# The first layer norm of the node stage: VectorE applies it, in place of ScalarE

## The chip, the core and the metric

The kernel runs on one core of a Trainium2 chip. The metric is the device time of the whole program in microseconds. The engines are named as the profile has them: PE is TensorE, DVE is VectorE, ACT is ScalarE, POOL is GpSimd, SP is SyncE. Each has its own queue of instructions, which it takes in order, and the queues meet only at semaphores. All synchronisation in this program is written out by hand: there is no scheduler and no automatic placing of waits.

## The reference, cut to what matters

Two graph layers run over 50,000 nodes of 128 features and 50,000 edges sorted by destination. The layer that this change touches ends in a dense part on each node:

```python
attn_out = out + x @ Wskip.T + bskip
h = _layernorm(x + attn_out, ln1_g, ln1_b)           # the first normalisation
f = leaky_relu(h @ W1.T + b1, 0.01) @ W2.T + b2
return _layernorm(h + f, ln2_g, ln2_b)               # the second
...
x = _layernorm(x + L0(x))                            # the third
h = relu(layernorm(x) * gamma + beta)                # the fourth, start of layer 1
xl, xr = h @ W_l + b_l, h @ W_r + b_r
```

The first normalisation computes (y - mean) / sqrt(var + 1e-5) for each node. Its scale `ln1_g` and shift `ln1_b` are applied later, after a transpose.

## The kernel before, in words

The program has four stages. The first (a) works on the edges of layer 0, the second (b, "the node stage") on the nodes, the third (c) on the edges of layer 1 and the fourth (d) on its result. Stages a, b and c go in 98 blocks of 512 rows, each block being a tile of 128 partitions by 4 lanes of 128 features (`W` = 512, `LANES` = 4).

The node stage is a software pipeline written by hand. Step `s` runs, on every engine, a piece of eight different blocks: `back(s, 1)` is the block that entered one step ago, `back(s, 7)` one that entered seven steps ago. `active(g)` says whether there is such a block. `b_step` exists once for each engine, and the order of the `if active(g)` parts in it is the order of that engine's queue. The first steps are written out, the middle ones are a hardware loop of 8 steps per turn, and the last ones are written out again.

Each of the four normalisations has a set of small tiles `b.ln[0]` to `b.ln[3]` (in the profile all are `b_ln_...`, and "ln0" below is the first). It is done in these parts:

- DVE: `statistics` (four BN_STATS, L658), `aggregate` (four BN_AGGR, L667) gives mean and variance in `mv`, `reciprocals` (L674) gives `rstd` from `sd`, `offsets` (L678) gives `nbias` = -mean x rstd.
- ACT: `root` (L685) gives `sd` = sqrt(var + eps), and `normalise` (L690) four ACTIVATEs of 128x128, one for each lane, as rstd x y + nbias. `rstd` and `nbias` are pointers to one number per partition.

For ln0 the input is `b.y`, made by DVE in L936 from the skip product in PSUM and the gathered attention sum; the output is `b.z`, which PE transposes (`turn`, L1426) in the step after, into bank 2. ACT brings it to `b.hT` (L1286), PE multiplies by `w1` (L1512), ACT (L1319) and DVE (L1012) apply the leaky relu, PE multiplies by `w2` (L1503, L1504), and DVE adds in L979. There is one `b.z` only, so that whoever writes it waits for `b.turned1` of the block before. DVE's L994 adds the biases of the layer-1 products, and L998 copies the squared norms. POOL gathers the next block's attention sums (L586, four indirect DMAs per step) and computes three additions or products of 128x512 (L597, L599, L601) after the second normalisation.

Semaphores of a normalisation: `moments`, `root`, `ready` (reciprocal and offset done, two per block) and `applied` (four per block).

Of the kernel before, what the change touches and what calls it, by code (L numbers as in the profile page):

```python
# [9 lines left out]
ALU = mybir.AluOpType  # L10
# [3 lines left out]
P = 128  # L14
LANES = 4
# [30 lines left out]
def back(blk, lag):  # L46
    return blk[0], blk[1] - lag, blk[2]


def parity(blk):  # L50
    return blk[1] % 2
# [7 lines left out]
def at(blk, size):  # L59
    return blk[0] * (2 * size) + blk[1] * size  # L60


def static(blk):
    return isinstance(blk[0], int)


def total(blk, per_block):

    return at(blk, per_block) + per_block


def part(blk, per_block, done):

    return at(blk, per_block) + done


def slot(blk, per_block):

    return blk[0] * per_block + (blk[1] // 2 + 1) * per_block


def since(blk, lag):

    return not static(blk) or blk[1] >= lag
# [23 lines left out]
def active(blk):  # L108
    return not static(blk) or 0 <= blk[1] < BLOCKS
# [7 lines left out]
def build(nc, t, out):  # L117
    ctx = ExitStack()
    with ctx:
        def sb(name, shape, dt=F32):  # L120
            return ctx.enter_context(nc.sbuf_tensor(name, shape, dt))
# [46 lines left out]
        epsc = sb("epsc", [P, 1])  # L168
# [151 lines left out]
        b = Phase()  # L320
# [336 lines left out]
            for j in range(LANES):  # L657
                eng.bn_stats(ln.stats[:, j, :], src[:, j * P:(j + 1) * P]).then_inc(ln.moments, 1)  # L658

        def aggregate(eng, ln, g):  # L660
            eng.wait_ge(ln.moments, part(g, 2 * LANES, LANES))
            if since(g, 1):
                eng.wait_ge(ln.root, total(back(g, 1), 1))
                eng.wait_ge(ln.ready, total(back(g, 1), 2))
            eng.sem_inc(ln.go, 1)
            for j in range(LANES):
                eng.bn_aggr(ln.mv[:, j, :], ln.stats[:, j, :]).then_inc(ln.moments, 1)  # L667
# [8 lines left out]
        def offsets(eng, ln, g):  # L676
            eng.wait_ge(ln.ready, part(g, 2, 1))
            eng.scalar_tensor_tensor(out=ln.nbias[:, :], in0=ln.mv[:, :, 0], scalar=-1.0, in1=ln.rstd[:, :],  # L678
                                     op0=ALU.mult, op1=ALU.mult).then_inc(ln.ready, 1)

        def root(eng, ln, g, eps=epsc):
            eng.wait_ge(ln.moments, total(g, 2 * LANES))
            if since(g, 1):
                eng.wait_ge(ln.ready, total(back(g, 1), 2))
            eng.activation(ln.sd[:, :], ln.mv[:, :, 1], ACT.Sqrt, bias=eps[:, 0:1]).then_inc(ln.root, 1)  # L685

        def normalise(eng, ln, src, dst, g):
            eng.wait_ge(ln.ready, total(g, 2))
            for j in range(LANES):
                eng.activation(dst[:, j * P:(j + 1) * P], src[:, j * P:(j + 1) * P], ACT.Identity,  # L690
                               bias=ln.nbias[:, j:j + 1], scale=ln.rstd[:, j:j + 1]).then_inc(ln.applied, 1)

        @block.vector
        def _(eng):
# [229 lines left out]
            def b_step(s):  # L924
                g = back(s, 4)
# [3 lines left out]
                g = back(s, 1)  # L929
# [7 lines left out]
                g = back(s, 4)  # L937
                if active(g):
                    aggregate(eng, b.ln[1], g)
                g = back(s, 1)  # L940
# [2 lines left out]
                    statistics(eng, b.ln[0], b.y[parity(g)], g)  # L943
                g = back(s, 1)
                if active(g):
                    aggregate(eng, b.ln[0], g)
                g = back(s, 6)
                if active(g):
                    eng.wait_ge(b.ln[2].applied, total(g, LANES))
# [1 line left out]
                g = back(s, 1)  # L951
                if active(g):
                    reciprocals(eng, b.ln[0], g)
                g = back(s, 1)
                if active(g):
                    offsets(eng, b.ln[0], g)
                g = back(s, 4)
                if active(g):
                    reciprocals(eng, b.ln[1], g)
                g = back(s, 6)  # L960
                if active(g):
                    aggregate(eng, b.ln[3], g)
                g = back(s, 5)
# [3 lines left out]
                g = back(s, 4)  # L967
                if active(g):
                    offsets(eng, b.ln[1], g)
                g = back(s, 5)  # L970
                if active(g):
                    aggregate(eng, b.ln[2], g)
                g = back(s, 3)
# [7 lines left out]
                g = back(s, 6)  # L981
                if active(g):
                    reciprocals(eng, b.ln[3], g)
                g = back(s, 5)
                if active(g):
                    reciprocals(eng, b.ln[2], g)
                g = back(s, 7)
# [7 lines left out]
                g = back(s, 7)  # L995
# [3 lines left out]
                g = back(s, 6)  # L999
                if active(g):  # L1000
                    offsets(eng, b.ln[3], g)
                g = back(s, 5)
                if active(g):
                    offsets(eng, b.ln[2], g)
                g = back(s, 2)
                if active(g):
                    for h in range(2):

                        eng.wait_ge(b.small_up, part(g, 2, h + 1))
                        if since(g, 1):  # L1010
                            eng.wait_ge(b.down, total(back(g, 1), 1))
                        eng.scalar_tensor_tensor(out=b.f[h], in0=bank[3 - h][:, :], scalar=cols[:, h:h + 1], in1=b.small[h],  # L1012
                                                 op0=ALU.add, op1=ALU.max).then_inc(b.act_up, 1)
            steps(eng, B_LAGS, b_step)
            wait_node_stores(eng)
            eng.memset(c.row[1], 0.0).then_inc(c.cleared, 1)
# [214 lines left out]
        def _(eng):  # L1231
# [43 lines left out]
            def b_step(s):  # L1275
                g = back(s, 4)
                if active(g):
                    root(eng, b.ln[1], g)
                g = back(s, 2)
                if active(g):  # L1280
                    k = parity(g)
                    eng.wait_ge(b.turned1, total(g, 1))
                    if since(g, 2):
                        eng.wait_ge(b.up, total(back(g, 2), 2))
                        eng.wait_ge(b.y2_ready, total(back(g, 2), 1))
                    eng.activation(b.hT[k], bank[2][:, :], ACT.Identity, bias=cols[:, 4:5], scale=cols[:, 3:4]).then_inc(b.h_ready, 1)  # L1286
                g = back(s, 1)
                if active(g):
                    root(eng, b.ln[0], g)
                g = back(s, 7)  # L1290
                if active(g):
                    eng.wait_ge(b.turned4, total(g, 1))
                    if since(g, 1):
                        eng.wait_ge(b.lr, total(back(g, 1), 2))
                    eng.activation(b.h1T, bank[6][:, :], ACT.Relu, bias=cols[:, 6:7], scale=cols[:, 5:6]).then_inc(b.h1_ready, 1)
                g = back(s, 7)
                if active(g):
                    eng.wait_ge(b.h1_ready, total(g, 1))
                    if since(g, 1):
                        eng.wait_ge(b.normed, total(back(g, 1), 1))  # L1300
                    eng.activation(b.sq, b.h1T, ACT.Square).then_inc(b.squared, 1)
                g = back(s, 1)
                if active(g):
                    if since(g, 1):
                        eng.wait_ge(b.turned1, total(back(g, 1), 1))
                    normalise(eng, b.ln[0], b.y[parity(g)], b.z, g)
                g = back(s, 5)
                if active(g):
                    root(eng, b.ln[2], g)
                g = back(s, 6)  # L1310
                if active(g):
                    root(eng, b.ln[3], g)
                g = back(s, 2)
                if active(g):
                    for h in range(2):
                        eng.wait_ge(b.up, part(g, 2, h + 1))
                        if since(g, 1):
                            eng.wait_ge(b.act_up, total(back(g, 1), 2))
                        eng.activation(b.small[h], bank[3 - h][:, :], ACT.Identity, bias=b1s[:, h:h + 1], scale=0.01).then_inc(b.small_up, 1)  # L1319
                g = back(s, 4)  # L1320
                if active(g):
                    if since(g, 1):
                        eng.wait_ge(b.y3_ready, total(back(g, 1), 3))
                    normalise(eng, b.ln[1], y2_bank[parity(g)], b.z2, g)
                g = back(s, 6)
                if active(g):
                    if since(g, 1):
                        eng.wait_ge(b.turned4, total(back(g, 1), 1))
                    normalise(eng, b.ln[3], b.x1[parity(g)], b.z4, g)
                g = back(s, 5)  # L1330
                if active(g):
                    k = parity(g)
                    if since(g, 2):
                        eng.wait_ge(b.x1_out[k], slot(back(g, 2), 16))
                        eng.wait_ge(b.ln[3].applied, total(back(g, 2), LANES))
                    normalise(eng, b.ln[2], b.y3[k], b.x1[k], g)
            steps(eng, B_LAGS, b_step)
            wait_node_stores(eng)

# [282 lines left out]
```

## Time and profile before

| | |
|---|---|
| median of three runs | 3930.5 us (3930.38 to 3936.56) |
| the profiled execution | 3933.56 us, its span 3931.8 us |
| granted TensorE clock, mean over the span | 0.777 |
| DVE busy | 3006.7 us, 76% |
| ACT busy | 2081.5 us, 53% |
| POOL busy | 2685.2 us, 68% |
| PE busy | 2081.7 us, 53% |

The shares are means over four stages with different limits. The node stage runs from about 1071 us to about 2105 us in the span; the others are not touched by the change.

### The profile page before, as it was taken

To read this page: it belongs to the slowest core of one execution; us is meant where nothing else is said; L and a number is where in the kernel's file an instruction comes from. 1 tells how busy PE (TensorE), PEld (TensorE's weight loads), DVE (VectorE), ACT (ScalarE), POOL (GpSimd) and SP (SyncE) were. 2 spreads that over 40 slices of the span, in tenths; PEclk is the share of its full clock that TensorE was granted. 3 is DMA by queue.
4 is the path that set the end of the run, shared out by engine and by line. 5 is a ranking of instruction groups with operands and counts; after the bars stand their busy time and mean duration, and the time that the engine had idled before them with its cause. 6 is when DMAs were issued, how large, how long until landed. Compare 5 with 4: busy or idle time off the path is not lost. (4 is left out here: it accounts for less than half of the span.)

```text
span 3931.8 us, 60778 instructions
## 1 busy us (share of the span) xinstructions
PE 2081.7 (53%) x9450; PEld 1453.6 (37%) x9450; DVE 3006.7 (76%) x12862; ACT 2081.5 (53%) x6720; POOL 2685.2 (68%) x2654
## 2 busy tenths in 40 slices
PE   5888888888689998999983000000000023444333
PEld 4777666777556666666662000000000011111111
DVE  5777777777689989999885888888888845666556
ACT  1233233232289999999994333333333325565555
POOL 5777777777477777777764777777777755555542
PEclk9999999999799999999995555555555556677666
DMA  3444444444345444454443444444444434445443
GB/s 91 135 135 140 136 135 140 132 139 139 113 129 162 154 153 156 152 160 154 153 145 102 124 127 130 124 125 132 125 131 124 126 98 137 133 152 156 146 131 120
DMA packets 264931, 530.23 MB, mean 135 GB/s; under 512 B 58029, under 2 KB 60529, under 8 KB 264577
## 3 DMA queue, kind: packets, MB, share of 16 engines
q1 hardware_dynamic: 189169, 370.96, 27.8%
q0 software_dynamic: 75408, 156.24, 15.6%
q14 instruction: 337, 2.76, 0.2%
q8 instruction: 17, 0.28, 0.0%
HBM read 318.76 MB, written 208.20 MB: 134 GB/s over the span
## 5 line engine op out<-in xcount | busy, mean ns | idle before, releaser
L646 POOL DMA_INDIRECT arena<-gat_d,a_lasti x392 | 388.9, 992 | 333.1 <-issue 329.7
L1544 PE MATMUL bank<-c_fixm,onesq 128*128 128x128 f32 x8 | 2.0, 437 | 1044.3 <-DVE c_fixt L1114 1044.3
L617 POOL DMA_INDIRECT arena<-xl_d,srcs x392 | 394.7, 1007 | 147.0 <-issue 119.3
L690 ACT ACTIVATE arena<-arena,b_ln_nbias,b_ln_rstd 128x128 f32<-128x128 f32 x1176 | 473.2, 492 | 17.9 <-DVE b_ln_nbias L678 17.9
L617 POOL DMA_INDIRECT arena<-xr_d,dsts x392 | 393.0, 1003 | 119.5 <-issue 78.0
L553 POOL DMA_INDIRECT arena<-in_x,srcs x392 | 375.0, 957 | 142.9 <-issue 142.3
L558 POOL DMA_INDIRECT arena<-in_x,dsts x392 | 386.4, 986 | 119.5 <-issue 100.3
L586 POOL DMA_INDIRECT arena<-agg_d,a_lasti x392 | 373.9, 954 | 119.3 <-issue 98.7
L1559 PE MATMUL bank<-arena,ident 128*128 128x512 f32 x196 | 170.5, 967 | 464.1 <-DVE arena L1181 464.1
L1544 PEld LDWEIGHTS bank<-c_fixm,onesq 128*128 128x128 f32 x8 | 1.8, 329 | 1044.4 <-issue 1044.4
L1426 PE MATMUL bank<-ident,arena 128*128 128x128 f32 x1568 | 263.6, 293 | 231.1 <-DMA arena<-in_x,srcs 156.3
L1358 ACT ACTIVATE arena<-arena,c_soft 128x32 f32<-128x32 f32 x1568 | 342.8, 306 | 3.2
L753 DVE CUSTOM_DVE_ANT_0 arena<-bank,arena 128x129 f32<-128x129 f32 x784 | 197.3, 289 | 190.6 <-PE bank L1446 169.7
L1254 ACT ACTIVATE arena<-bank,a_take 128x128 f32<-128x128 f32 x784 | 212.8, 383 | 227.9 <-DVE a_part L793 182.2
L1426 PEld LDWEIGHTS bank<-ident,arena 128*128 128x128 f32 x1568 | 178.3, 149 | 312.5 <-issue 198.6
L1350 ACT ACTIVATE c_soft<-c_gap 128x32 f32<-128x32 f32 x98 | 22.6, 230 | 471.7 <-DVE c_gap L1057 471.7
L1559 PEld LDWEIGHTS bank<-arena,ident 128*128 128x128 f32 x196 | 54.2, 305 | 555.7 <-DVE arena L1181 476.8
L658 DVE BATCH_NORM_STATS2 b_ln_stats<-arena 128x6 f32<-128x128 f32 x1176 | 248.0, 274 | 13.5 <-ACT arena L690 10.6
L1445 PE MATMUL bank<-keyx,arena 128*128 128x258 f32 x784 | 249.6, 401 | 2.0 <-DVE a_soft L753 2.0
L1446 PE MATMUL bank<-keye,arena 66*128 66x258 f32 x784 | 249.1, 400 | 0.0
L1449 PE MATMUL bank<-valx,arena 128*128 128x256 f32 x784 | 246.1, 396 | 0.0
L1450 PE MATMUL bank<-vale,arena 66*128 66x256 f32 x784 | 241.6, 390 | 0.0
(207 smaller groups left out, 6720.1 us busy)
## 6 DMA issues: line engine op xcount, KB each, us to landing
state_d<-arena SPq DMA_DIRECT2D x98, 520.0 KB
gat_d<-arena SPq DMA_DIRECT2D x98, 272.0 KB, 2.6
agg_d<-arena SPq DMA_DIRECT2D x98, 256.0 KB
arena<-in_xT SPq DMA_DIRECT2D x98, 256.0 KB
arena<-in_x SPq DMA_DIRECT2D x98, 256.0 KB
x_d<-arena SPq DMA_DIRECT2D x98, 256.0 KB
xl_d<-arena SPq DMA_DIRECT2D x98, 256.0 KB
xr_d<-arena SPq DMA_DIRECT2D x98, 256.0 KB
```

What stands on the lines that cost most here:

```text
L553: eng.indirect_dma_start(a.xs[ring(s, GATHERED)][:, j * P:(j + 1) * P], None, t["x"][:, :], bass.IndirectOffsetOnAxis(ap=srcs[:, at_col + ...
L558: eng.indirect_dma_start(a.xd[ring(s, GATHERED)][:, j * QCOL:j * QCOL + P], None, t["x"][:, :], bass.IndirectOffsetOnAxis(ap=dsts[:, at_co ...
L586: eng.indirect_dma_start(b.agg[k][:, j * P:(j + 1) * P], None, agg_d[:, :], bass.IndirectOffsetOnAxis(ap=a.lasti[:, at_col + j:at_col + j ...
L617: eng.indirect_dma_start(buf[ring(s, GATHERED)][:, j * P:(j + 1) * P], None, tab[:, :], bass.IndirectOffsetOnAxis(ap=col[:, at_col + j:at_ ...
L646: eng.indirect_dma_start(d.g[s % 3][:, j * GROW:(j + 1) * GROW], None, gat_d[:, :], bass.IndirectOffsetOnAxis(ap=a.lasti[:, n:n + 1].bitca ...
L658: eng.bn_stats(ln.stats[:, j, :], src[:, j * P:(j + 1) * P]).then_inc(ln.moments, 1)
L690: eng.activation(dst[:, j * P:(j + 1) * P], src[:, j * P:(j + 1) * P], ACT.Identity, bias=ln.nbias[:, j:j + 1], scale=ln.rstd[:, j:j + 1]) ...
L1358: eng.activation(c.pv[k][:, q], c.xl[ring(g, GATHERED)][:, q], ACT.Copy, scale=so[:, i:i + 1]).then_inc(c.weighted, 1)
L1426: mm = eng.transpose(dst[:, j * P:(j + 1) * P], src[:, j * P:(j + 1) * P], ident[:, :])
L1445: eng.matmul(bank[1 + j % 2][:, 0:H0 * QCOL], a.xsT[k][:, q], keyx[:, :], start=True, stop=False)
L1446: eng.matmul(bank[1 + j % 2][:, 0:H0 * QCOL], a.ext[k][:, q], keye[:, :], start=False, stop=True).then_inc(a.keys, 1)
L1449: eng.matmul(value_bank(g, j), a.xsT[k][:, q], valx[:, :], start=True, stop=False)
```

## The change

For ln0 alone, DVE applies the normalisation itself: four TENSOR_SCALARs of 128x128 per block that subtract the mean and multiply by `rstd`, both read as pointers to one number per partition. They stand where `offsets` stood, right behind the reciprocal. `offsets` and ACT's `normalise` of ln0 are left out, `ready` counts one per block instead of two, and the wait for `turned1` goes from ACT to DVE. The other three normalisations are as before.

```diff
-        def aggregate(eng, ln, g):
+        def aggregate(eng, ln, g, per_block=2):
             eng.wait_ge(ln.moments, part(g, 2 * LANES, LANES))
             if since(g, 1):
                 eng.wait_ge(ln.root, total(back(g, 1), 1))
-                eng.wait_ge(ln.ready, total(back(g, 1), 2))
+                eng.wait_ge(ln.ready, total(back(g, 1), per_block))
+                if per_block == 1:
+                    eng.wait_ge(ln.applied, total(back(g, 1), LANES))
...
-        def root(eng, ln, g, eps=epsc):
+        def root(eng, ln, g, eps=epsc, per_block=2):
             eng.wait_ge(ln.moments, total(g, 2 * LANES))
             if since(g, 1):
-                eng.wait_ge(ln.ready, total(back(g, 1), 2))
+                eng.wait_ge(ln.ready, total(back(g, 1), per_block))
...
# DVE's b_step
-                    aggregate(eng, b.ln[0], g)
+                    aggregate(eng, b.ln[0], g, 1)
...
-                    offsets(eng, b.ln[0], g)
+                    eng.wait_ge(b.ln[0].ready, total(g, 1))
+                    if since(g, 1):
+                        eng.wait_ge(b.turned1, total(back(g, 1), 1))
+                    for j in range(LANES):
+                        q = slice(j * P, (j + 1) * P)
+                        eng.tensor_scalar(b.z[:, q], b.y[parity(g)][:, q], b.ln[0].mv[:, j, 0:1], b.ln[0].rstd[:, j:j + 1],
+                                          ALU.subtract, ALU.mult).then_inc(b.ln[0].applied, 1)
...
# ACT's b_step
-                    root(eng, b.ln[0], g)
+                    root(eng, b.ln[0], g, per_block=1)
...
-                g = back(s, 1)
-                if active(g):
-                    if since(g, 1):
-                        eng.wait_ge(b.turned1, total(back(g, 1), 1))
-                    normalise(eng, b.ln[0], b.y[parity(g)], b.z, g)
```

How the queues change is seen in the instruction order of a step of the loop. On DVE, before, from the BN_STATS of ln3 to the reciprocal of ln1 (REGISTER_ALU computes the value for a wait; `x3` stands for three more of the same):

```order
L658 BN_STATS b_ln3_stats<-arena 128x6 [waits b_ln3_moments,b_ln2_applied]
L658 BN_STATS b_ln3_stats<-arena 128x6 x3
L672 REGISTER_ALU [waits b_ln0_applied]
L674 RECIPROCAL b_ln0_rstd<-b_ln0_sd 128x4 [waits b_ln0_root,b_ln0_moments]
L677 REGISTER_ALU
L678 SCALAR_TENSOR_TENSOR b_ln0_nbias<-b_ln0_mv,b_ln0_rstd 128x4 [waits b_ln0_ready]
L671 REGISTER_ALU
L672 REGISTER_ALU [waits b_ln1_applied]
L674 RECIPROCAL b_ln1_rstd<-b_ln1_sd 128x4 [waits b_ln1_root,b_ln1_moments]
```

The same stretch of DVE's queue with the change:

```order
L658 BN_STATS b_ln3_stats<-arena 128x6 [waits b_ln3_moments,b_ln2_applied]
L658 BN_STATS b_ln3_stats<-arena 128x6 x3
L674 REGISTER_ALU [waits b_ln0_applied]
L676 RECIPROCAL b_ln0_rstd<-b_ln0_sd 128x4 [waits b_ln0_root,b_ln0_moments]
L963 TENSOR_SCALAR arena<-arena,b_ln0_mv,b_ln0_rstd 128x128 [waits b_turned1,b_ln0_ready]
L963 TENSOR_SCALAR arena<-arena,b_ln0_mv,b_ln0_rstd 128x128 x3
L673 REGISTER_ALU
L674 REGISTER_ALU [waits b_ln1_applied]
L676 RECIPROCAL b_ln1_rstd<-b_ln1_sd 128x4 [waits b_ln1_root,b_ln1_moments]
```

The small SCALAR_TENSOR_TENSOR of ln0 is gone, and four TENSOR_SCALARs of 128x128 stand in its place, ahead of the reciprocal of ln1 and of all that follows in the step; the first of them carries the wait for `b_turned1`.

On ACT, before, from the root of ln0 to the roots of ln2 and ln3:

```order
L685 ACTIVATE b_ln0_sd<-b_ln0_mv,epsc 128x4 [waits b_ln0_ready,b_ln0_moments]
L1292 REGISTER_ALU
L1295 ACTIVATE arena<-bank6,cols 128x512 [waits b_lr,b_turned4]
L1301 ACTIVATE arena<-arena 128x512 [waits b_normed,b_h1_ready]
L688 REGISTER_ALU [waits b_turned1]
L690 ACTIVATE arena<-arena,b_ln0_nbias,b_ln0_rstd 128x128 [waits b_ln0_ready]
L690 ACTIVATE arena<-arena,b_ln0_nbias,b_ln0_rstd 128x128 x3
L685 ACTIVATE b_ln2_sd<-b_ln2_mv,epsc 128x4 [waits b_ln2_ready,b_ln2_moments]
L685 ACTIVATE b_ln3_sd<-b_ln3_mv,epsc 128x4 [waits b_ln3_ready,b_ln3_moments]
```

The same stretch of ACT's queue with the change:

```order
L687 ACTIVATE b_ln0_sd<-b_ln0_mv,epsc 128x4 [waits b_ln0_ready,b_ln0_moments]
L1300 REGISTER_ALU
L1303 ACTIVATE arena<-bank6,cols 128x512 [waits b_lr,b_turned4]
L1309 ACTIVATE arena<-arena 128x512 [waits b_normed,b_h1_ready]
L687 ACTIVATE b_ln2_sd<-b_ln2_mv,epsc 128x4 [waits b_ln2_ready,b_ln2_moments]
L687 ACTIVATE b_ln3_sd<-b_ln3_mv,epsc 128x4 [waits b_ln3_ready,b_ln3_moments]
```

The four ACTIVATEs of ln0 between L1301 and the root of ln2 are gone, and the root of ln2 stands right behind L1301 (now L1309).

## Rows read from the trace of the kernel before

**Rows 1.** The page, part 2: busy tenths in 40 equal slices of the span.
```profile
DVE  5777777777689989999885888888888845666556
ACT  1233233232289999999994333333333325565555
```

**Rows 2.** Windows: from:to, us, then busy us (x) of PE, PEld, DVE, ACT, POOL.
```profile
1100.00:2045.00 945.00, 849.11 (x4779) 582.66 (x4777) 856.85 (x4354) 918.00 (x2312) 701.92 (x649) 1.00 0.48 153
```

**Rows 3.** The source view of L936: ns min/median/max, first to last start.
```profile
L936 DVE TENSOR_TENSOR arena<-bank,arena x98: 672/676/692, 1071.2 to 2045.0; 128x512 f32<-128x512 f32 x98
```

**Rows 4.** Waits from 1100 to 2045 us: total us, times, longest.
```profile
ACT b_ln_sd L685 <- DVE b_ln_mv L667: 19.9, 37, 1.3
...
DVE b_ln_mv L667 <- DVE b_ln_stats L658: 29.1, 104, 0.6
...
DVE b_ln_stats L658 <- issue: 19.3, 21, 1.8
...
DVE b_ln_rstd L674 <- ACT b_ln_sd L685: 11.5, 53, 0.5
```

**Rows 5.** Timeline of ACT in one step: start us, us, instruction.
```profile
1506.90 0.31 ACT L685 ACTIVATE b_ln_sd<-b_ln_mv,epsc 128x4 f32<-128x4 f32 x1
...
1508.44 1.64 ACT L690 ACTIVATE arena<-arena,b_ln_nbias,b_ln_rstd 128x128 f32<-128x128 f32 x4
...
1509.99 0.47 ACT L685 ACTIVATE b_ln_sd<-b_ln_mv,epsc 128x4 f32<-128x4 f32 x2
```

**Rows 6.** Timeline of DVE in the same step; in brackets, idle before.
```profile
1504.46 0.68 DVE L936 TENSOR_TENSOR arena<-bank,arena 128x512 f32<-128x512 f32 x1
...
1507.46 0.16 DVE L674 RECIPROCAL b_ln_rstd<-b_ln_sd 128x4 f32<-128x4 f32 x1
...
1507.66 0.16 DVE L678 SCALAR_TENSOR_TENSOR b_ln_nbias<-b_ln_mv,b_ln_rstd 128x4 f32<-128x4 f32 x1
...
1507.77 0.18 DVE L674 RECIPROCAL b_ln_rstd<-b_ln_sd 128x4 f32<-128x4 f32 x1
...
1509.33 0.38 DVE L667 BATCH_NORM_AGGREGATE b_ln_mv<-b_ln_stats 128x2 f32<-128x6 f32 x4
...
1509.63 0.72 DVE L979 SCALAR_TENSOR_TENSOR arena<-bank,cols,arena 128x512 f32<-128x512 f32 x1
...
1510.58 0.31 DVE L674 RECIPROCAL b_ln_rstd<-b_ln_sd 128x4 f32<-128x4 f32 x2 [0.23 <-ACT b_ln_sd L685]
...
1514.43 0.68 DVE L936 TENSOR_TENSOR arena<-bank,arena 128x512 f32<-128x512 f32 x1
```

**Rows 7.** Timeline of DVE after the edge stage: two TENSOR_SCALARs with one pointer.
```profile
1053.18 0.28 DVE L884 TENSOR_SCALAR a_fixm<-ident,a_soft 128x128 f32<-128x128 f32 x1
1053.38 0.28 DVE L885 TENSOR_SCALAR a_fixt<-arena,a_soft 128x128 f32<-128x128 f32 x1
```

**Rows 8.** Groups by line and form: xcount | busy us, mean ns | idle before.
```profile
L1114 DVE COPY c_fixt<-arena 128x128 f32<-128x128 f32 x1 | 0.2, 220 | 0.0
...
L1243 ACT ACTIVATE arena<-bank 128x512 f32<-128x512 f32 x98 | 58.5, 597 | 165.5 <-PE bank L1426 164.0 <-issue 1.4
...
L1286 ACT ACTIVATE arena<-bank,cols 128x512 f32<-128x512 f32 x98 | 76.4, 779 | 2.8 <-PE bank L1426 2.8
...
L805 DVE TENSOR_SCALAR a_hot<-iota,which 128x128 f16<-128x128 f16 x392 | 98.2, 251 | 0.0
```

**Rows 9.** Timelines of POOL and PE, in the same step of the node stage.
```profile
1503.80 0.66 PE L1426 MATMUL bank<-ident,arena 128*128 128x128 f32 x4 [0.24 <-DVE arena L1012]
...
1507.16 0.98 POOL L586 DMA_INDIRECT arena<-agg_d,a_lasti  x1
```

**Rows 10.** Timeline in the attention stage: a POOL gather and a DVE copy.
```profile
2524.00 0.94 POOL L617 DMA_INDIRECT arena<-xl_d,srcs  x1 [0.30 <-issue]
...
2524.55 0.39 DVE L1079 COPY c_soft<-c_soft 128x8 f32<-128x8 f32 x1
```

**Rows 11.** The source view of L1079, columns as in rows 3.
```profile
L1079 DVE COPY c_soft<-c_soft x98: 175/345/396, 2132.8 to 3151.8; 128x8 f32<-128x8 f32 x98
```

## The prediction, made before the changed kernel was run

> **What bounds the kernel now.** First the page, in its 40 slices of some 98 us each. The change touches only the node stage, which begins at 1071 us [rows 3]: from there ACT's digit is 8 or 9 for ten slices, and DVE's is 8 or 9 in the same ones [rows 1]. Two engines are nearly full together, so the question is which of them the other waits for. Next the windows view, over the stretch in which the pipeline is full, 1100 to 2045 us: of 945 us ACT is busy 918.0, DVE 856.9, PE 849.1 and POOL 701.9 [rows 2]. The 98 blocks start at DVE's L936 between 1071.2 and 2045.0 us [rows 3], which is (2045.0 - 1071.2) / 97 = 10.04 us for a step, and 945 / 10.04 = 94 steps in that stretch. ACT is idle 27 us in it, 0.3 per step; DVE 88 us, 0.94 per step.
>
> The waits say what these idle times are. ACT's is mostly a wait for DVE: the root waits 19.9 us for the aggregate [rows 4]. Of DVE's 88 us, 29.1 are the aggregate waiting for DVE's own statistics (write, then read), 19.3 are BN_STATS waiting for nothing the profile shows but issue, up to 1.8 at once, and only 11.5 are a wait for ACT, in the pair of reciprocals of ln3 and ln2 [rows 4]. So ACT sets the pace by a hair, and DVE stands right behind: in the step shown, from L936 to L936, 1514.43 - 1504.46 = 9.97 us [rows 6], DVE waits 0.23 us for ACT. Take that away, and its own pace is 9.97 - 0.23 = 9.74 us. This is what the reader is to keep: a DVE that is idle 9% of the time has 0.2 us of slack in a step, since the rest of its idle time is its own latency.
>
> **What the change removes.** ACT loses four ACTIVATEs, from 1508.44 to the next start at 1509.99: 1.55 us a step [rows 5]. DVE loses the offset, from its start at 1507.66 to the next start at 1507.77: 0.11 us [rows 6]. Starts are what counts, since an instruction's reported time runs on while the next is already under way.
>
> **What it adds.** Four TENSOR_SCALARs, 128x128 float32, SBUF to SBUF, with two pointers each. No such instruction is in the trace. The nearest has one pointer: its reported time is 0.28 us, and the next one starts 1053.38 - 1053.18 = 0.20 us after it [rows 7]. That is the lower bound. What a second pointer costs must be bounded too. A DVE copy of the same shape without a pointer is reported at 0.220 us [rows 8], so the first pointer costs 0.06. On ACT, 128x512 from PSUM takes 0.597 us with no pointer and 0.779 with two [rows 8]: 0.18 for two, so the second is not free there. I take 0.06 for the second one on DVE too, so 0.26 us from start to start, and keep 0.20 as the other end.
>
> The sum for DVE is 4 x 0.26 - 0.11 = 0.93 us a step, and 4 x 0.20 - 0.11 = 0.69 at the lower end. The gap ahead of the first is that of the offset now, 1507.66 after 1507.46, as it too waits for the reciprocal [rows 6]. Nothing covers this time: everything DVE does later in the step stands behind it, among it the aggregate of ln2 at 1509.33, for which ACT's root waits, and L979 at 1509.63, for which PE waits.
>
> **What the step then looks like.** ACT passes L1301, finds the root of ln2 next, and that needs the aggregate, now 0.93 us later. The 1.55 us saved on ACT turn into a wait at this root. From 1509.99 to the end of the next step's root of ln0 ACT works in one piece; by the same step that is 9.97 - (1509.99 - 1506.90) + 0.31 = 7.19 us [rows 5, 6]. With the aggregate over at 1509.33 + 0.38 + 0.93 = 1510.64 and a lag of 0.12 us, ACT has that root done at 1517.95; DVE comes to its reciprocal at 1507.46 + 9.74 + 0.93 = 1518.13. ACT is in time by some 0.2 us, so the loop through ACT doesn't bind, though it is close. PE's turn of z ends at 1503.80 + 0.66 = 1504.46, and DVE's new wait for it comes at 1507.66 [rows 6, 9]: 3.2 us of room, no cost. PE turns z one step after it is written, and z is ready sooner than before: no cost and no gain. No DMA is moved.
>
> DVE also gets something back, its wait for ACT. Before, ACT began the two roots at 1509.99, because it was still normalising; the aggregate was over at 1509.71. Now it begins 0.12 after the aggregate, takes 0.47, and DVE goes on 0.12 later, 0.71 after the aggregate, against L979's end at 0.64 after it (1509.63 + 0.72 - 1509.71). 0.07 of 0.23 stays, so 11.5 x 0.16 / 0.23 = 8 us come back; the 94 - 53 = 41 steps that had no such wait gain one of 0.07, 3 us. I take 5 us back.
>
> The sum: 94 x 0.93 = 87, less 5, is 82 us. In the first steps, before 1100 us, the pipeline fills, and I count nothing. Against the profiled execution, a span of 3931.8 becomes 3931.8 + 82 = 4013.8; its own time of 3933.6 lies 3 us above the median of the runs, so for the median I say 3930.5 + 82 = 4012.5, or **4013 us**, 2.1% slower.
>
> **The rivals.**
> *The second pointer is free.* Then 94 x 0.69 - 5 = 60 us, 3990. For it: one row of 0.20 is all there is on DVE. If the longer step also hid half of the issue waits of 19.3 us, 3980. Against it: the ACT rows.
> *DVE and POOL get in each other's way.* A DVE copy of 128x8 is reported at 0.39 us when it starts 0.55 us into a POOL gather that lasts 0.94 [rows 10], and at least 0.175 otherwise [rows 11]. In the node stage a gather of POOL starts at 1507.16 [rows 9], and DVE's first TENSOR_SCALAR would start at 1507.66, 0.50 into it, at the very place. That costs 0.39 - 0.175 = 0.215 us a step, 20 us, together 4033. Against it: in the edge stage, where POOL gathers nearly without a break (L553, L558), 392 TENSOR_SCALARs of 128x128 in float16, with one pointer, average 0.251 us [rows 8], no more than the 0.28 of the float32 ones when POOL is idle. The Trainium skill, "SBUF — State Buffer", section "SBUF: two separate sides", makes it stronger: DVE in a two-port mode and POOL lock one pair of ports for a whole instruction, and the loser stands still.
> *The gather holds DVE to its end.* If the first TENSOR_SCALAR could only begin when the gather is over, at 1507.16 + 0.98 = 1508.14, that is 0.48 us a step, 45 us, and 4058. For it: the copy of 0.39 us ends at 2524.94, just as its gather does [rows 10]. Against it: it then took only 0.215 longer than its least, and the mean of 0.251 above. This is what the rule of that page gives if it is taken to the letter.
> *The idle time takes it in: faster.* DVE's idle 0.94 us a step is just above the 0.93 added. If ACT's lateness were the cause of it, DVE would fill its gaps, ACT would be free, and the 11.5 us of waiting for ACT would go: 3919. It decides at 11.5 / 94 = 0.12 us: if more than that of the 0.93 stays uncovered in a step, the gain is gone. Against it: the waits name ACT for 11.5 of the 88 us.
> *Nearly all of it is hidden,* 0.75 us or more of the 0.93, and the time comes out within 0.2% of 3930.5: no row speaks for it.
>
> **How the numbers follow.** The forecast has 0.42, the free pointer 0.25, POOL's gathers with 0.215 us 0.20, the gather that holds DVE to its end 0.05, the idle time 0.04, no change to speak of 0.04. The range is 3975 to 4040: it takes in the free pointer with some issue time hidden at its lower end, and the copy's delay at its upper end with 7 us for the spread of the runs (6 us over three), and leaves out the 4058 and the faster cases. About 0.2%, 8 us, is what can be told from no change here. Faster 0.04, same 0.04, slower 0.92.
>
> **What the profile would show.** Right: TENSOR_SCALARs 0.26 us from start to start; the distance between L936s up by 0.9 on the mean, to 10.9; DVE's busy share of the full stage at about 92%, ACT's near 75%, with the root of ln2 and ln3 waiting for the aggregate for over 1 us a step; the other stages unchanged. Wrong: a first TENSOR_SCALAR reported much longer than the other three means POOL's gather holds it; a distance of 0.20 means the pointer is free; reciprocals of ln0 that wait for the root would mean that the loop through ACT binds after all.

## The result, and the profile after

The changed kernel takes 3993.4 us (median of 4 runs, 3988.2 to 3999.6) against 3930.4 us for the kernel before (4 runs, 3915.5 to 3936.6) on the same chip: ratio 1.0166, 95% interval 1.0134 to 1.0199. It is 63 us slower. The forecast was 4013 us, with a range of 3975 to 4040. The sign and the range held, but the two largest steps behind the number did not, and their errors had opposite signs.

| us | before | after | difference |
|---|---|---|---|
| profiled execution / its span | 3933.6 / 3931.8 | 3999.6 / 3997.8 | +66.0 span |
| node stage, first to last start of the addition that makes `b.y` | 973.8 | 1017.2 | +43.4 |
| third stage, first to last start of its first addition | 1016.6 | 1035.1 | +18.5 |
| rest of the span | 1941.4 | 1945.5 | +4.1 |

The windows view of the changed kernel, over the same stretch as in [rows 2]:

```profile
1100.00:2045.00 945.00, 818.13 (x4567) 568.96 (x4568) 887.38 (x4418) 748.92 (x1856) 672.28 (x621) 0.98 0.46 147
```

DVE is busy 887.38 of 945 us, 94% (before 91%), ACT 748.92, 79% (before 97%): the node stage is now DVE's alone. The forecast had 92% and 75%. The source views of the addition (L938, L936 before, [rows 3]) and of the new instruction:

```profile
L938 DVE TENSOR_TENSOR arena<-bank,arena x98: 672/674/692, 1068.8 to 2086.0; 128x512 f32<-128x512 f32 x98
...
L963 DVE TENSOR_SCALAR arena<-arena,b_ln_mv,b_ln_rstd x392: 334/342/671, 1072.9 to 2089.9; 128x128 f32<-128x128 f32 x196
```

The distance between two blocks is (2086.0 - 1068.8) / 97 = 10.49 us, up by 0.45 from 10.04. The forecast had 0.9. The waits of the full stage, 1100 to 2105 us (total us, times, longest), as in [rows 4]:

```profile
ACT b_ln_sd L687 <- DVE b_ln_mv L669: 203.5, 115, 3.7
...
DVE b_ln_mv L669 <- DVE b_ln_stats L658: 26.7, 106, 0.5
DVE b_ln_stats L658 <- issue: 12.8, 10, 1.4
...
DVE b_ln_rstd L676 <- ACT b_ln_sd L687: 0.3, 1, 0.3
```

ACT's root now waits 203.5 us for DVE's aggregate instead of 19.9; DVE's reciprocals wait 0.3 us for ACT instead of 11.5. A step on DVE's timeline, as in [rows 6]:

```profile
1512.80 1.11 DVE L963 TENSOR_SCALAR arena<-arena,b_ln_mv,b_ln_rstd 128x128 f32<-128x128 f32 x4
1513.83 0.17 DVE L676 RECIPROCAL b_ln_rstd<-b_ln_sd 128x4 f32<-128x4 f32 x1
1513.92 0.35 DVE L669 BATCH_NORM_AGGREGATE b_ln_mv<-b_ln_stats 128x2 f32<-128x6 f32 x4
```

Four TENSOR_SCALARs take 1513.83 - 1512.80 = 1.03 us from start to start: 0.26 each, as forecast. The pair of reciprocals of ln3 and ln2, later in this step, starts 0.74 us after L987 without a wait; before it was 0.95 after L979 (now L987), 0.23 of it a wait [rows 6]. The same step on ACT's timeline, as in [rows 5], and on POOL's:

```profile
1515.62 0.48 ACT L687 ACTIVATE b_ln_sd<-b_ln_mv,epsc 128x4 f32<-128x4 f32 x2 [2.02 <-DVE b_ln_mv L669]
```

```profile
1512.25 0.99 POOL L586 DMA_INDIRECT arena<-agg_d,a_lasti  x1
```

ACT's 1.55 us have become a wait of 2.02 us at the root of ln2 and ln3. DVE's group begins 0.55 us into POOL's gather, the very overlap that the second and the third rival spoke of, and is not delayed: 95 of the 98 groups begin inside a gather, and in each of them the second TENSOR_SCALAR starts 0.26 us after the first. What the gather does change is the reported time. In 61 of the 98 blocks the first of the four is reported at 0.44 to 0.54 us instead of 0.34 to 0.35, ending some 0.03 us behind the gather; in the step shown it is 0.46. The prediction had named this as a sign that the gather holds DVE, but only the reported end is held, and no start. From the first start to the reciprocal behind the group it is 1.03 to 1.06 us in 95 of the 98 blocks. Two of the others lie in the first steps, where the instruction behind the group comes late. In the third, at 1107 us, the first TENSOR_SCALAR is held, and not by a gather but by POOL's addition in L601:

```profile
1107.00 1.44 DVE L963 TENSOR_SCALAR arena<-arena,b_ln_mv,b_ln_rstd 128x128 f32<-128x128 f32 x4
```

```profile
1106.32 1.26 POOL L601 TENSOR_TENSOR arena<-arena 128x512 f32<-128x512 f32 x1
```

It is reported at 0.671 us, the longest of its line, the next one starts 0.59 us after it instead of 0.26, just as POOL's addition ends, and the group takes 1.36 us. The same happens at the same block, with 0.672 to 0.677 us, in five of the kernels below (one_pointer and the changed kernel with 1, 16, 32 and 75 memsets). In the second run of the changed kernel (after_again) only 0.08 us of the addition is left when that group begins, and nothing is held. No other group begins beside it, so it costs 0.33 us in all.

The other half of the result is where nothing was edited. The waits of DVE in the third stage, before (2130 to 3150 us) and after (2170 to 3200 us):

```profile
DVE arena L1031 <- DMA arena<-xr_d,dsts: 43.1, 65, 4.0
DVE arena L1031 <- issue: 32.5, 10, 3.5
```

```profile
DVE arena L1039 <- issue: 71.0, 10, 7.3
DVE arena L1039 <- DMA arena<-xr_d,dsts: 25.0, 33, 4.0
```

L1031, now L1039, is the first instruction of a turn of that stage's hardware loop. "Issue" means that DVE waits for nothing that the waits view shows. One of these stops in each timeline, and what the DMA view has of the instruction queue during it (packets, MB, share):

```profile
2307.74 0.69 DVE L1031 TENSOR_TENSOR arena<-arena 128x512 f32<-128x512 f32 x1 [3.42 <-issue]
```

```profile
q14 instruction: 1, 0.01, 1.5%
```

```profile
2353.03 0.69 DVE L1039 TENSOR_TENSOR arena<-arena 128x512 f32<-128x512 f32 x1 [7.17 <-issue]
```

```profile
q14 instruction: 3, 0.02, 1.3%
```

Ten jumps back to the loop's start cost 38.5 us more, and the waits for the gathers that follow shrink by 18.1 us; that the gathers ran on meanwhile is the plain reading. The difference of 20 us is close to the stage's 18.5. The queue of instructions tells what happens in a stop: the core loads pieces of its program, 8192 bytes a packet, one packet in the short stop and three in the long one. This holds for every such stop of every kernel in this document: 3 packets, once in each of those kernels 4, in the long ones, and 1, a single time 2, in the short ones. The profile does not say which engine's instructions a packet brings.

### The profile page after: what moved, and what is told of

Read it like the earlier page. It is cut to its first block and busy times, and to the rows that moved or that the text cites. A ratio compares the mean times of both kernels' runs of the same rounds, so it can differ in the third digit from the quotient of the medians.

```text
span 3997.8 us, 60757 instructions
## 1 busy us (share of the span) xinstructions
PE 2091.8 (52%) x9450; PEld 1466.8 (37%) x9450; DVE 3078.2 (77%) x13156; ACT 1939.9 (49%) x6328; POOL 2702.9 (68%) x2654
## 5 line engine op out<-in xcount | busy, mean ns | idle before, releaser
L617 POOL DMA_INDIRECT arena<-xr_d,dsts x392 | 407.0, 1038 | 119.4 <-issue 86.5
L692 ACT ACTIVATE arena<-arena,b_ln_nbias,b_ln_rstd 128x128 f32<-128x128 f32 x784 | 313.0, 501 | 13.2 <-DVE b_ln_nbias L680 13.2
L597 POOL TENSOR_TENSOR arena<-arena,rows 128x512 f32<-128x512 f32 x98 | 124.6, 1271 | 201.7 <-ACT arena L692 201.6
```

Of the source, the lines that this page charges most:

```text
L617: eng.indirect_dma_start(buf[ring(s, GATHERED)][:, j * P:(j + 1) * P], None, tab[:, :], bass.IndirectOffsetOnAxis(ap=col[:, at_col + j:at_ ...
```

## The experiments

Two questions: why a step became only 0.45 us longer when 0.93 was added to DVE's queue, and why the third stage changed. Each row below gives the ratio to the kernel before on the same chip, the lengths of the two stages as in the table above, and the total of DVE's stops at the third loop's jump. The lengths and stops are those of one profiled execution of each kernel.

| kernel | ratio (95% interval) | median | node stage | third stage | stops |
|---|---|---|---|---|---|
| before | | 3930.4 | 973.8 | 1016.6 | 32.5 |
| after | 1.0166 (1.0134 to 1.0199) | 3993.4 | 1017.2 | 1035.1 | 71.0 |
| after_again | 1.0146 (1.0129 to 1.0163) | 3989.2 | 1016.7 | 1035.0 | 70.5 |
| one_pointer | 1.0104 (1.0087 to 1.0121) | 3972.0 | 1000.8 | 1035.3 | 70.3 |
| both | 1.0179 (1.0162 to 1.0196) | 4003.8 | 1048.2 | 1017.3 | 32.5 |
| relief | 0.9984 (0.9974 to 0.9993) | 3923.5 | 969.6 | 1013.4 | 31.2 |
| lanes1 | 0.9988 (0.9978 to 0.9999) | 3929.0 | 974.9 | 1015.9 | 31.8 |
| lanes2 | one run | 3939.1 | 986.9 | 1011.9 | 30.0 |
| before_pad53 | 0.9997 (0.9985 to 1.0009) | 3926.4 | 975.8 | 1014.6 | 31.4 |
| before_pad71 | 1.0062 (1.0043 to 1.0080) | 3946.1 | 974.2 | 1032.6 | 69.0 |
| after_pad75 | 1.0103 (1.0086 to 1.0120) | 3972.6 | 1014.8 | 1017.2 | 31.5 |
| after_pad1 | one run | 3976.1 | 1015.9 | 1025.7 | 67.7 |
| after_pad16 | one run | 3955.0 | 1016.3 | 1011.9 | 31.9 |
| after_pad32 | one run | 3961.6 | 1016.4 | 1013.6 | 33.6 |

**One pointer instead of two** (one_pointer): the changed kernel without the subtraction.

```diff
-  b.ln[0].mv[:, j, 0:1], b.ln[0].rstd[:, j:j + 1], ALU.subtract, ALU.mult)
+  b.ln[0].rstd[:, j:j + 1], None, ALU.mult)
```

> The changed kernel, with TENSOR_SCALARs that only multiply by the inverse deviation (one pointer, no subtraction of the mean; the output is then not the reference's). DVE theory: starts 0.20 us apart instead of 0.26, duration 0.28 instead of 0.34, so 0.24 us less per step of the node stage and the distance from the first to the last L938 about 22 us shorter than the 1017 us of the changed kernel. Rival, that the pointers cost nothing at the pace because the queue of DVE is the limit there: the same 1017 us. Placement theory: as no instruction is added or taken away on DVE, its stop at the jump back of the loop of the third stage stays at about 7.1 us, and that stage at 1035 us. Total about 40 us above the kernel before, against about 63 of the changed one.

A group of four and the reciprocal behind it, on DVE's timeline of this run:

```profile
1508.15 0.91 DVE L963 TENSOR_SCALAR arena<-arena,b_ln_rstd 128x128 f32<-128x128 f32 x4
1508.97 0.16 DVE L676 RECIPROCAL b_ln_rstd<-b_ln_sd 128x4 f32<-128x4 f32 x1
```

0.82 us for four, 0.205 each. The second pointer costs 0.05 an instruction, and without it the node stage is 16.4 us shorter (22 was forecast), 0.17 a step of the 0.21 removed. Its total, 42 us above the kernel before, and its third stage came as expected.

**DVE's work added, ACT's kept** (both): the kernel before, and DVE normalises the four lanes too, into a tile that nobody reads. The new semaphore `z_dve` is waited for in two more places, ahead of the aggregate of ln0 and of the addition into `b.y`.

```diff
             if since(g, 1):
+                if ln is b.ln[0]:
+                    eng.wait_ge(z_dve, total(back(g, 1), LANES))
                 eng.wait_ge(ln.root, total(back(g, 1), 1))
...
+                        eng.wait_ge(z_dve, total(back(g, 2), LANES))
                     eng.tensor_tensor(b.y[k], bank[1][:, :], b.agg[k], ALU.add).then_inc(b.y_ready, 1)
...
                     offsets(eng, b.ln[0], g)
+                    if since(g, 1):
+                        eng.wait_ge(z_dve, total(back(g, 1), LANES))
+                    for j in range(LANES):
+                        q = slice(j * P, (j + 1) * P)
+                        eng.tensor_scalar(b.zz[:, q], b.y[parity(g)][:, q], b.ln[0].mv[:, j, 0:1], b.ln[0].rstd[:, j:j + 1], ALU.subtract, ALU.mult).then_inc(z_dve, 1)
```

> The kernel before, in which ACT still normalises and DVE does the four TENSOR_SCALARs as well, into a tile that nobody reads. DVE theory: DVE alone sets the step, so that what ACT was freed from is worth nothing; the step is that of the changed kernel plus the 0.11 us of the offset that stays, 1017 + 10 = 1027 us from the first to the last y addition. Rival, that the relief of ACT pays for part of the addition: a step longer than the changed kernel's by a good part of 1.55 us, 1060 us or more. ACT should then be busy about 93% of the full stage. Placement theory: the stop at the jump of the third stage takes yet another value than 3.2 or 7.1 us, since DVE's program is some 80 instructions longer than before.

The node stage took 1048.2 us, 31 longer than in the changed kernel: between the 1027 of the theory and the 1060 of the rival. It would be wrong to call these 31 us the worth of ACT's relief, since the trace names other causes for most of them. Waits of DVE from 1100 to 2120 us:

```profile
DVE b_ln_mv L671 <- DVE b_ln_stats L660: 40.7, 104, 0.8
DVE b_ln_stats L660 <- issue: 18.1, 10, 2.0
...
DVE b_ln_rstd L678 <- ACT b_ln_sd L689: 0.3, 1, 0.3
```

The first line was 26.7 in the changed kernel, 14 us less: the aggregate of ln0, which alone has the added wait, starts 0.69 us after the last BN_STATS instead of 0.53 (means), behind one more register computation and one more wait instruction of DVE's queue. The second, the stop at the node loop's jump, was 12.8. The offset, which this kernel keeps, is another 6 us (0.069 a step). That is 25 of the 31. DVE's waits that name ACT are 0.9 us in the whole stage, although ACT is busy 932.40 of 1020 us, 91%. So the theory, that ACT's relief is worth nothing here, is nearer than its number: of the 21 us that it missed, 14 are the experiment's own wait.

The stops of the third stage were the short ones, not a third value as expected, so that the medians of the two kernels lie only some 10 us apart.

**ACT relieved, nothing added to DVE** (relief):

```diff
-        def normalise(eng, ln, src, dst, g):
+        def normalise(eng, ln, src, dst, g, n=LANES):
...
-            for j in range(LANES):
+            for j in range(n):
...
-  normalise(eng, b.ln[0], b.y[parity(g)], b.z, g)
+  normalise(eng, b.ln[0], b.y[parity(g)], b.z, g, 1)
```

> The kernel before, in which ACT normalises one lane of four for the first norm and nothing else changes (the other three lanes of z stay zero; the output is not the reference's). DVE theory: DVE stands right behind ACT, so 1.16 us less on ACT give only its waits of 11.5 us back: 974 us from the first to the last y addition become about 963. Rival, that ACT alone was the bound of the stage: 94 x 1.16 = 109 us less, 865 us. The time of the whole about 3920 against 3930 by the first, 3825 by the second. Placement theory: DVE's program has one or two instructions more, all else alike, so the third stage keeps its 1017 us and its stop of 3.2 us.

The node stage shortened by 4.2 us. Two waits of this run, 1100 to 2045 us:

```profile
ACT b_ln_sd L686 <- DVE b_ln_mv L668: 116.1, 124, 1.4
...
DVE b_ln_rstd L675 <- ACT b_ln_sd L686: 0.3, 1, 0.3
```

Taking three of four ACTIVATEs off ACT turned into a wait for DVE, 116.1 us against 19.9 in [rows 4]. DVE's wait for ACT, 11.5 us before, went as the prediction said. The gain of 4.2 is less than that and less than the 11 forecast: the table of steps below has 0.124 us a step gained where the wait was, and 0.054 lost between the reciprocal of ln0 and the aggregate of ln3, though DVE does the same work there. Why it is lost stays open; this kernel also counts 1 instead of 4 in two waits of DVE.

**One lane or two lanes on DVE** (lanes1, lanes2): the kernel before, with the first one or two lanes of ln0 normalised by DVE, the others by ACT. For one lane:

```diff
                     offsets(eng, b.ln[0], g)
+                    if since(g, 1):
+                        eng.wait_ge(b.turned1, total(back(g, 1), 1))
+                    for j in range(1):
+                        q = slice(j * P, (j + 1) * P)
+                        eng.tensor_scalar(b.z[:, q], b.y[parity(g)][:, q], b.ln[0].mv[:, j, 0:1], b.ln[0].rstd[:, j:j + 1], ALU.subtract, ALU.mult).then_inc(z_dve, 1)
...
-            for j in range(LANES):
+            for j in range(first, LANES):
```

> A split: DVE does one lane of four with a TENSOR_SCALAR, ACT the other three; the offset stays on DVE. DVE gets 0.26 us more a step, of which the changed kernel shows some 0.25 taken in by gaps behind short instructions and by the wait for ACT; ACT gets 0.39 less. DVE theory: 974 us from the first to the last y addition stay within 970 to 985. Rival, that each TENSOR_SCALAR costs its full 0.26: 974 + 24 = 998 us. Placement theory: the third stage takes its own value between 1017 and 1035 us, with the stop at its jump, since DVE's program grows by about 17 to 35 instructions.

> The split with two lanes on DVE and two on ACT, the offset stays. DVE theory: one TENSOR_SCALAR more than with one lane, and the gaps are used up by now, so about 0.26 us a step more, 24 us: 998 us from the first to the last y addition if one lane takes 974. Rival, that gaps take in two of them: 980 us.

The first lane costs nothing in the node stage (974.9 against 973.8), the second some 12 us (986.9, one run; neither the 998 nor the 980 expected), and the third and fourth, in the changed kernel, 30 together. The 12 are not the second lane's alone: about half lies between the addition into `b.y` and the reciprocal of ln0 (3.091 us a step against 3.031 with one lane), where the aggregate of ln0 has an added wait in both splits and starts 0.06 us later with two lanes. And the 30 are net of the offset, which the splits keep and the changed kernel leaves out. Two lanes add 0.52 us and make the step 0.15 longer (10.339 against 10.189), four add 0.92 net and make it 0.49 longer. So DVE had room for about 0.4 us a step, one TENSOR_SCALAR and a half, and the rest is paid. The third stage kept its short stops in both, where a value of its own had been expected.

**Where the node stage's step changed.** From DVE's timelines of the full stage, the distances between the starts of marked instructions, each a mean over 92 steps in us. The marks are the addition into `b.y`; the reciprocal of ln0; the aggregate of ln3; the addition in L979; the pair of reciprocals of ln3 and ln2; the bias addition in L994; and the next addition into `b.y`.

```
                     before   relief   after  one_pointer   both
b.y -> recip ln0      3.065    3.064    3.069    3.070     3.224
recip ln0 -> aggr ln3 0.608    0.663    1.320    1.130     1.389
aggr ln3 -> L979      1.716    1.710    1.633    1.629     1.628
L979 -> recip pair    0.849    0.725    0.736    0.736     0.740
recip pair -> L994    0.253    0.260    0.266    0.270     0.278
L994 -> next b.y      3.697    3.753    3.652    3.672     3.722
step                 10.189   10.175   10.675   10.506    10.982
```

The step grew by 0.486 us, times 92 is 44.7 us; the stage grew by 43.4, 1.3 less, which lies in its first steps. The part with the edit grew by 0.712, not 0.92, and 0.08, 0.11 and 0.045 came back in the third, fourth and sixth rows.

**The place of the third stage's loop.** Two kernels with memsets of DVE, 128x1 each, ahead of the third stage; they run once, and their own time is within a few us.

```diff
+            for i in range(53):
+                eng.memset(dstf[:, i:i + 1], 0.0)
             eng.memset(c.row[1], 0.0).then_inc(c.cleared, 1)
```

> The kernel before, with 53 memsets of one column on DVE between the node stage and the third stage (53 is by how many instructions DVE's program had grown ahead of the third stage's loop in the changed kernel). Placement theory (what the third stage lost in the changed kernel comes from where DVE's loop lies in its program): the stop at the jump back goes from 3.2 to about 7 us, ten times, and the third stage from 1017 to about 1035 us; the node stage stays at 974 us. Total about 3930 + 18 + 4 (the memsets) = 3952 us. Rival, that the third stage is slower because of what the node stage leaves behind or by chance: it stays at 1017 us, total 3934.

> The changed kernel, with 75 such memsets at the same place, so that DVE's program ahead of the third loop is 128 instructions longer than in the kernel before. Placement theory, if what counts repeats after 128 instructions: the stop at the jump falls from 7.1 back to 3.2 us, the third stage from 1035 to 1017 us, total 3993 - 18 + 5 = 3980 us. If it repeats over a longer distance: another value of the stop, anywhere from 0 to 10 us. Rival, that placement has nothing to do with it: stop and stage as in the changed kernel, total 3998.

> The changed kernel again, on the same chip as the padded ones. Placement theory: stop of 7.1 us and 1035 us in the third stage as in its first profile, and 1017 us in the node stage. Chance: the third stage is back near 1017 us. Total 1.013 to 1.020 times the kernel before.

75 memsets (after_pad75) took the extra stops out of the changed kernel: 31.5 us instead of 70.5, third stage 1017.2 instead of 1035.0, ratio 1.0103 instead of 1.0146. Its profiled execution, 3947.9 us, was 18 us below the next of its five; that lies in the rest of the span (1914.1 us, 1945.5 in the changed kernel's), not in the two stages of the table. 53 memsets did not put them into the kernel before. That looked like a miss of the theory of place, but the count behind 53 had left out the instructions that the profile does not list. Counted in the whole program, the loop of the changed kernel ends at DVE's instruction 3409, that of before at 3338 and with 53 memsets at 3391; 71 memsets are the number that fits. The 75 rested on the same count, so their effect says nothing of a repetition after 128 instructions. Four kernels more, with the same edit and 71, 1, 16 and 32 memsets:

> The kernel before with 71 one-column memsets of DVE ahead of the third stage, so that DVE's loop of that stage ends at instruction 3409 of its whole program (REGISTER_ALUs, waits and branches counted), as in the changed kernel; in the kernel before it ends at 3338, and with 53 memsets it ended at 3391. Theory: the place of the loop in DVE's own program makes the stop at the jump. Then the stop behind each turn is 7.1 to 7.3 us here, 71 us over ten turns, the third stage takes 1034 to 1036 us, and the time is 3945 to 3952, ratio 1.004 to 1.006. Rival: it needs the changed ACT program or something else of the changed kernel. Then the stop is 3.2 to 3.5 us, the third stage takes 1014 to 1018, and the time is within 0.2% of 3930.

> The changed kernel with one memset of 128x1 more ahead of the third stage, so that the loop ends at instruction 3410. If the stop depends on a single place (the end at one instruction past a multiple of 16, as 3409 is, and none of the ends 3338, 3391, 3400, 3422 and 3484 of the kernels with the short stop is), it is 3.2 to 3.5 us and the third stage takes 1014 to 1018 us. If it is a wider stretch of places round 3409, it stays at 7.1 to 7.3, and the stage at 1034 to 1036.

> The changed kernel with 16 memsets more, the loop ends at instruction 3425. If places repeat every 16 instructions, the stop is 7.1 to 7.3 us again and the third stage takes 1034 to 1036 us. If 3409 is a place of its own, or if the period is 32 or more, the stop is 3.2 to 3.5 and the stage 1014 to 1018.

> The changed kernel with 32 memsets more, the loop ends at instruction 3441. If places repeat every 16 or every 32 instructions, the stop is 7.1 to 7.3 us again and the third stage takes 1034 to 1036 us. Otherwise it is 3.2 to 3.5 and 1014 to 1018.

Seventy-one memsets make the untouched kernel slower by 0.62% (interval 0.43% to 0.80%), with the same stops, the same longer third stage and an unchanged node stage (974.2). With one memset the changed kernel keeps its long stops (67.7), but its third stage took 1025.7 us where 1034 to 1036 had been expected; the waits for the gathers were the shorter (19.3 us). So a shift of DVE's program ahead of the loop is enough, and no change in what any engine computes is needed. Such a shift moves the loop and lengthens the whole of DVE's program at once, and no run separates the two. The stops are long with the loop's end at 3409 and 3410, and short at 3336, 3338, 3385, 3391, 3400, 3422, 3425, 3441 and 3484 (the 33.6 of after_pad32, at 3441, has ten further waits of 0.3 in it). A single place is ruled out by 3410, and a repetition every 16 or 32 instructions by 3425 and 3441. Why this narrow stretch needs two more loads of instructions at each jump stays open.

## Why the prediction was right, and where it was wrong

- **What bounds the stage: right.** DVE stood right behind ACT. With three ACTIVATEs of four taken from ACT (relief) the node stage gained 4.2 us, and ACT's saving turned into a wait for DVE.
- **The price of an instruction: right.** 0.26 us from start to start, 0.205 with one pointer. The rival of the free pointer falls.
- **POOL's gather: right that it costs nothing, on the thin evidence of float16 instructions.** Both rivals, with 0.215 us and with a hold to the gather's end, fall: the group starts 0.55 us into a gather of 0.99 and still takes 1.03 us, and at no block did it wait for a gather's end. The sign named for such a hold, a first TENSOR_SCALAR reported much longer than the others, did come (61 of 98 blocks), and it cost nothing, as the next start came 0.26 us later all the same. The copy of [rows 10] is of this kind: in the kernel before, 50 of the 98 copies of L1079 start with over 0.3 us of a gather left, and every one of them is reported as ending within 0.01 us of that gather's end, while the other 48 take 0.175 to 0.177. Behind 47 of the 50 copies DVE waits for a DMA; behind the other three the next instruction starts 0.196 us after the copy, before its reported end. So the 0.215 was no delay, but a difference of two reported times, where the prediction had said itself that starts are what counts. The rule weighed there is that of the Trainium skill ("SBUF — State Buffer", section "SBUF: two separate sides"): DVE in a two-port mode and POOL lock the ports for a whole instruction, and the loser stands still. Beside the gathers the trace agrees with it in the reported ends alone, and the instruction behind does not stand still; beside POOL's addition L601 the next start was late too, by 0.33 us, at one block. Whether these TENSOR_SCALARs use a two-port mode no run shows.
- **ACT's 1.55 us turn into a wait at the root of ln2, PE's turn is no limit, the loop through ACT does not bind: right.** 2.02 us of wait in the step shown; DVE's reciprocals wait for ACT 0.3 us in the whole stage.
- **"Nothing covers this time", 0.93 us a step: wrong by half.** This is the term that was mis-sized: 0.486 a step was measured. Of 0.92 (0.11 for the offset taken off), 0.21 did not appear where the edit is. The shown step has most of it: before, the aggregate of ln3 started 0.25 us after the reciprocal of ln1 (0.25 = 1508.02 - 1507.77, its 1508.02 from the same timeline as [rows 6]); now it starts 0.09 after it (1513.92 - 1513.83). So the prediction counted a piece of DVE's idle time as its own latency that is there only behind a run of short instructions. In the kernel with four long ones ahead it is gone, with one pointer and in "both" as well. The trace supports one reading: DVE's queue takes the wait in front of this aggregate 0.14 us before the aggregate starts in the kernel before, and 0.90 us before it, during the long instructions, in the changed one (medians over 92 steps). No run varies this by itself. The stop at the node loop's own jump shrank too, from 19.3 to 12.8 us.
- **5 us regained from the wait for ACT: too small.** L979 to the pair of reciprocals fell by 0.113 us a step, 10 us over 92 steps. The kernel relief shows much the same, 0.124, without any work added, which ties it to ACT.
- **ACT's relief as worth only DVE's wait for it: right, as far as the runs tell.** Alone it gave 4.2 us. With ACT's work kept and DVE's added ("both"), the stage is 31 us longer than the changed kernel's, but 14 of these are at a wait that the experiment itself added, 6 are the offset and 5 the loop's jump, while DVE waits for ACT 0.9 us in all. What is left, some 5 us, no run ties to an engine.
- **"The other stages unchanged": wrong.** 18.5 us came from the third loop's jump. The prediction had no term for it. Without it, the changed kernel would be about 1% slower: 1.0103 with 75 memsets.

Worked with the measured terms, 92 x 0.486 = 44.7, less 1.3 in the first steps, plus 18.5 is 61.9 us, against 63.0 by the medians. The forecast of 82 was near by luck, because a term twice too large stood beside one that was missing. With the node stage's change alone, a ratio of 1.0103, the time would be some 3971 us, below the range of 3975 to 4040.

## What to carry to other kernels

Idle time of the bounding engine that "waits for itself" is not all fixed: where it lies behind short instructions, long ones ahead of it take some of it in, and the first piece of added work can be free (here one 128x128 TENSOR_SCALAR of four). A control experiment that keeps one engine's work needs waits of its own, and these cost time too: here 14 of the 31 us that looked like the worth of ACT's relief were one added wait on the bounding engine. So compare the controls step by step, part by part, before naming a cause. When a stage that was not edited changes, look at the "issue" stops at its loop jump and at the packets of the instruction queue in them, and pad the program once before crediting or blaming the edit: 71 short instructions that run once moved this kernel by 0.6%.

## What the runs showed of the hardware

- A hardware loop's jump costs DVE a stop of 2.8 to 3.5 us in the third stage for most places of the loop in the program, and 6.6 to 7.6 us when its 391 instructions end at 3409 or 3410. In the short stop the core's instruction queue moves one packet of 8192 bytes, in the long one three. Over ten turns that is 35 to 39 us more, and the third stage is longer by 9 to 19 us against the kernel before (1016.6).
- A DVE TENSOR_SCALAR of 128x128 float32 goes at 0.205 us with one pointer and at 0.26 with two.
- Beside a POOL gather the first of four TENSOR_SCALARs of 128x128 is often reported as ending with the gather (0.44 to 0.54 us instead of 0.34, 61 of 98 blocks), and so is a copy of 128x8 (50 of 98, up to 0.396 us instead of 0.176), but the next TENSOR_SCALAR starts 0.26 us after the first all the same. POOL's addition of 128x512 held the next start once, to 0.59 us.
- One more register computation and one more wait in DVE's queue, ahead of an aggregate that follows short instructions, cost 0.16 us a step ("both" against the changed kernel), though the semaphore waited for had been raised in the step before.
